# A transformer layer on eight cores: Strassen's scheme for the Q, K and V projections of two token blocks, and P's normalisation on another engine

## The diff under test

In units 1 to 6 the twelve items of blocks 3 and 4 are replaced by three groups (K, Q, V). A group takes the 2048 x 256 weights and the 1024 tokens as 2 x 2 blocks and forms the four results with seven products of half the depth (Strassen's scheme in Winograd's form). The token sums T1 to T4 are made once; the weight sums S1 to S4 are made by VectorE in each group. Partial results stay in PSUM: ScalarE copies a bank to another one, and later products are added there. Units 0 and 7 stay as they were. The sums take the room of the second weight buffer, so weights are held once and loaded as soon as the unit before has used them. The exponentials' buffers go from 8 to 6, those of the outputs from 4 to 2 and those of the rotation from 3 to 2. P is normalised by VectorE, in place, instead of ScalarE. The attention steps stand 53/16 quarters apart instead of 7/2.

```diff
+NG = 18
+QP = 2 * 112 + 6 * 106
...
+RAW_B = ("k0", "k1", "q1", "v0", "v1", "k2", "q2", "v2")
...
+def group(g):
+    u, n = divmod(g, 3)
+    return u + 1, "kqv"[n]
+GI = [28 * (g // 3 + 1) + 16 + 4 * (g % 3) for g in range(NG)]
+GQ = [unit_q(g // 3 + 1) + 64 + 14 * (g % 3) for g in range(NG)]
...
-S_KEY = [44 + (7 * s) // 2 + max(0, 16 - s // 4) for s in range(NSTEP)]
-T_KEY = [k + 5 for k in S_KEY]
+S_KEY = [44 + (7 * s) // 2 + max(0, 16 - s // 4) if s < 32 else
+         unit_q(s // 32) + 53 + (53 * (s % 32)) // 16 for s in range(NSTEP)]
+T_KEY = [k + 4 for k in S_KEY]
 G_KEY = [T_KEY[4 * g + 3] + (14 if g < 56 else 8) for g in range(NGRP)]
 V_KEY = [k + 4 for k in G_KEY]
-PAIR_LAST = [i for i in range(NPROJ) if item(i)[2] != "v" and item(i)[3] == 1]
...
+T_GA = table((6 * g + n, GQ[g] + k) for g in range(NG)
+             for n, k in enumerate((2, 4, 6, 8, 10, 14)))
+T_GS = table((4 * g + n, GQ[g] + k) for g in range(NG)
+             for n, k in enumerate((-1, 1, 2, 8)))
+T_GC = table((g, GQ[g] + 12) for g in range(NG))
+T_TT = table((n, 118 + 3 * n) for n in range(16))
...
-    wb = [[at(f"wb{j}{k}", [128, 4096], F16, 81920 + 24576 * j + 8192 * n)
-           for n, k in enumerate("kvq")] for j in range(2)]
+    wb = {k: at(f"wb{k}", [128, 4096], F16, 81920 + 8192 * n)
+          for n, k in enumerate("kvq")}
+    tb = {n: at(f"tb{n}", [128, 4096], F16, o) for n, o in
+          ((1, 106496), (2, 114688), (4, 122880), (3, 202752))}
+    sb1 = at("sb1", [128, 1024], F16, 194560)
+    sb2 = at("sb2", [128, 1024], F16, 200704)
+    vtg = at("vtg", [128, 512], F32, 218112)
+    u3g = at("u3g", [128, 512], F32, 186368)
...
+        def gr_a(kind, blk):
+            if blk == "S1":
+                return sb1[:, :].rearrange("p (k c) -> p k c", c=128)
+            if blk == "S2":
+                return sb2[:, :].rearrange("p (k c) -> p k c", c=128)
+            h, kh = {"A11": (0, 0), "A12": (0, 1), "A21": (1, 0),
+                     "A22": (1, 1), "S3": (1, 0), "S4": (0, 1)}[blk]
+            return wb[kind][:, :].rearrange(
+                "p (k h c) -> p k h c", h=2, c=128)[
+                :, 8 * kh:8 * kh + 8, h, :]
+        def gr_b(blk):
+            if blk[0] == "T":
+                return tb[int(blk[1])][:, :]
+            kh = int(blk[1]) - 1
+            return ln1T[2 + int(blk[2])][:, kh * 4096:(kh + 1) * 4096]
+        def gr_bank(which):
+            if which in "XV":
+                return ptr["XV".index(which)][:, :].bitcast(F32)
+            return pj_bank("YZ".index(which))
+        PRODS = (("X", "A11", "B11"), ("V", "S1", "T1"), ("Y", "S2", "T2"),
+                 ("X", "A12", "B21"), ("Z", "S3", "T3"), ("Y", "S4", "B22"),
+                 ("Z", "A22", "T4"))
+        def pe_group(tn, g, j):
+            u, kind = group(g)
+            p, hf = divmod(j, 2)
+            which, ablk_, bblk_ = PRODS[p]
+            if j == 0:
+                if g == 0:
+                    tn.wait_ge(fs["sTe0"], NT0)
+                    tn.wait_ge(fs["sTe1"], NT0)
+                    tn.wait_ge(fs["sTT"], 16)
+                else:
+                    tn.wait_ge(fs["sEv"], GI[g - 1] + 2)
+            if j == 2:
+                tn.wait_ge(fs["sGS"], 4 * g + 1)
+                if g >= 1:
+                    tn.wait_ge(fs["sGF"], 4 * (g - 1) + 2)
+            if j == 4:
+                tn.wait_ge(fs["sGF"], 4 * g + 1)
+                tn.wait_ge(fs["sGS"], 4 * g + 2)
+            if j == 8:
+                tn.wait_ge(fs["sGF"], 4 * g + 3)
+                tn.wait_ge(fs["sGS"], 4 * g + 3)
+            if j == 10:
+                tn.wait_ge(fs["sGS"], 4 * g + 4)
+            if j == 12:
+                tn.wait_ge(fs["sGF"], 4 * g + 4)
+            bank_, a, b = gr_bank(which), gr_a(kind, ablk_), gr_b(bblk_)
+            fresh = p < 2
+            ins = None
+            if kind == "v":
+                for tt in (2 * hf, 2 * hf + 1):
+                    for k in range(8):
+                        ins = tn.matmul(
+                            bank_[:, tt * 128:(tt + 1) * 128],
+                            b[:, k * 512 + tt * 128:k * 512 + tt * 128 + 128],
+                            a[:, k, :],
+                            start=(fresh and tt == 0 and k == 0), stop=(k == 7),
+                            skip_group_check=True)
+            else:
+                for k in range(4 * hf, 4 * hf + 4):
+                    ins = tn.matmul(bank_, a[:, k, :],
+                                    b[:, k * 512:(k + 1) * 512],
+                                    start=(fresh and k == 0), stop=(k == 7),
+                                    skip_group_check=True)
+            if j == 13:
+                ins.then_inc(fs["sItem"], 4)
+            elif hf == 1:
+                ins.then_inc(fs["sGP"], 1)
+        def gr_dst(g, b, h):
+            u, kind = group(g)
+            if kind == "v":
+                return vr[b][:, :].rearrange(
+                    "p (t h c) -> p t h c", h=2, c=128)[:, :, h, :]
+            r = PAIRS[u, b, kind]
+            return eb[r % 2][:, h * 512:(h + 1) * 512]
+        def gr_dst_free(e, g, b):
+            u, kind = group(g)
+            if kind == "v":
+                e.wait_ge(fs["sPV"], 8 * u)
+            else:
+                e.wait_ge(fs["sRope"], PAIRS[u, b, kind] - 1)
+        def gr_src(g, ap):
+            if group(g)[1] == "v":
+                return ap.rearrange("p (t c) -> p t c", c=128)
+            return ap
+        def act_group(sc, g, n):
+            u, kind = group(g)
+            x = SCALE if kind == "q" else 1.0
+            if n == 0:
+                sc.wait_ge(fs["sEv"], GI[g])
+                sc.wait_ge(fs["sGV"], 2 * g)
+                sc.wait_ge(fs["sGP"], 6 * g + 1)
+                sc.copy(gr_bank("Y"), gr_bank("X")).then_inc(fs["sGF"], 1)
+            elif n == 1:
+                sc.wait_ge(fs["sGP"], 6 * g + 2)
+                sc.activation(vtg[:], gr_bank("V"), AF.Copy, scale=x
+                              ).then_inc(fs["sGF"], 1)
+            elif n == 2:
+                sc.wait_ge(fs["sGP"], 6 * g + 3)
+                sc.copy(gr_bank("Z"), gr_bank("Y")).then_inc(fs["sGF"], 1)
+            elif n == 3:
+                gr_dst_free(sc, g, 3)
+                sc.wait_ge(fs["sGP"], 6 * g + 4)
+                sc.activation(gr_dst(g, 3, 0), gr_src(g, gr_bank("X")),
+                              AF.Copy, scale=x).then_inc(fs["sEv"], 2)
+            elif n == 4:
+                sc.wait_ge(fs["sGP"], 6 * g + 5)
+                sc.activation(u3g[:], gr_bank("Z"), AF.Copy, scale=x
+                              ).then_inc(fs["sGF"], 1)
+            else:
+                sc.wait_ge(fs["sItem"], GI[g] + 4)
+                sc.activation(gr_dst(g, 3, 1), gr_src(g, gr_bank("Z")),
+                              AF.Copy, scale=x).then_inc(fs["sEv"], 2)
+        def dve_gsum(v, n):
+            g, i = divmod(n, 4)
+            u, kind = group(g)
+            if i == 0:
+                ws = {"k": sWK, "v": sWV, "q": sWQ}[kind]
+                v.wait_ge(ws[u % 2], 64 * (u // 2 + 1))
+                if g >= 1:
+                    v.wait_ge(fs["sGP"], 6 * (g - 1) + 3)
+                v.tensor_add(gr_a(kind, "S1"), gr_a(kind, "A21"),
+                             gr_a(kind, "A22")).then_inc(fs["sGS"], 1)
+            elif i == 1:
+                v.wait_ge(fs["sGS"], 4 * g + 1)
+                v.tensor_sub(gr_a(kind, "S2"), gr_a(kind, "S1"),
+                             gr_a(kind, "A11")).then_inc(fs["sGS"], 1)
+            elif i == 2:
+                v.wait_ge(fs["sItem"], GI[g] - (GI[g] % 28 - 16))
+                v.tensor_sub(gr_a(kind, "S3"), gr_a(kind, "A11"),
+                             gr_a(kind, "A21")).then_inc(fs["sGS"], 1)
+            else:
+                v.wait_ge(fs["sGP"], 6 * g + 4)
+                v.wait_ge(fs["sGS"], 4 * g + 2)
+                v.tensor_sub(gr_a(kind, "S4"), gr_a(kind, "A12"),
+                             gr_a(kind, "S2")).then_inc(fs["sGS"], 1)
+        def dve_group(v, g):
+            u, kind = group(g)
+            gr_dst_free(v, g, 4)
+            v.wait_ge(fs["sGP"], 6 * g + 6)
+            v.wait_ge(fs["sGF"], 4 * g + 2)
+            if kind == "q":
+                v.scalar_tensor_tensor(gr_dst(g, 4, 0), gr_bank("Y"), SCALE,
+                                       vtg[:], OP.mult, OP.add
+                                       ).then_inc(fs["sGV"], 1)
+            else:
+                v.tensor_add(gr_dst(g, 4, 0), gr_src(g, gr_bank("Y")),
+                             gr_src(g, vtg[:])).then_inc(fs["sGV"], 1)
+            v.wait_ge(fs["sGF"], 4 * g + 4)
+            v.tensor_add(gr_dst(g, 4, 1), gr_src(g, u3g[:]), gr_src(g, vtg[:])
+                         ).then_inc(fs["sGV"], 1)
+        def dve_tt(v, n):
+            i, part = divmod(n, 4)
+            c = slice(part * 1024, part * 1024 + 1024)
+            o, x, y = (("T1", "B12", "B11"), ("T3", "B22", "B12"),
```

(150 more changed lines are left out.)

65 lines of the change are left out of this document (32 added, 33 removed).

## The computation

```python
def layer(x):                                   # x: 2 x 8192 x 2048, 16 heads of 128
    x = x + attn(layernorm(x)); x = x + ffn(layernorm(x)); return x
def attn(x):
    q, k, v = x @ Wq.T, x @ Wk.T, x @ Wv.T      # each 2048 x 2048, then 16 heads of 128
    q, k = rope(q), rope(k)
    # blocks of 512 queries see their own and the previous 512 keys,
    # masked to key > i and key <= i + 512
    p = softmax(where(mask, q @ k.T * 128 ** -0.5, -inf))
    return (p @ v) @ Wo.T
def ffn(x):
    d = gelu(fp16(x) @ W0.T + bias0)            # 2048 -> 8192
    return fp16(fp16(d) @ W1.T + bias1)         # 8192 -> 2048
```

## The kernel as it stood

| | before |
|---|---|
| time, median of 3 runs | 2780.72 us |
| time of the profiled execution | 2780.0 us |
| span in its trace, slowest core | 2778.4 us (cores 2765.3 to 2778.4) |
| TensorE busy | 2722.5 us (98%) |
| VectorE busy | 1562.0 us (56%) |
| ScalarE busy | 1018.8 us (37%) |
| normalisation of P, ScalarE, 128x512 f16 | 256 x 720 ns = 184.3 us |
| row maximum, VectorE, 128x512 from PSUM | 256 x 692 ns = 177.2 us |
| products of P's tile with a mask, VectorE, 128x512 f16 | 417 to 425 ns each |
| V's weights, from issue to landing | 12.1 us |
| granted TensorE clock, 240 to 960 us | 1.00 |

### Profiler output for the unedited kernel

One profiled execution on the slowest core, in us unless ns is written; L12 is line 12 of the kernel. 1 busy time (PEld: TensorE's weight loads), 2 busy tenths in 40 slices (PEclk: granted clock), 3 DMA queues, 4 the chain that ended last, 5 costly groups with the idle time before them and its releaser, 6 DMA issues.

```text
span 2778.4 us, 45487 instructions; the slowest of 8 cores (2765.3 to 2778.4 us)
## 1 busy us (share of the span) xinstructions
PE 2722.5 (98%) x15362; PEld 1424.8 (51%) x15362; DVE 1562.0 (56%) x2989; ACT 1018.8 (37%) x1820; POOL 153.9 (6%) x272
## 2 busy tenths in 40 slices
PE   5899999999999999999999999999999999999999
PEld 3566666666666654444444444444444444444444
DVE  5755555555555554455555655555555456655555
ACT  5756666566565642223222222222211111111111
POOL 1100000000000000000000000000000000010000
PEclk9999999999999999999999999999999999999999
DMA  9482534525345787897777666777469667977665
GB/s 250 138 127 51 95 59 81 92 49 92 61 78 103 137 206 218 236 248 161 157 152 150 149 138 140 161 170 163 123 177 222 181 165 195 244 178 198 162 172 178
DMA packets 280615, 420.73 MB, mean 151 GB/s; under 512 B 182596, under 2 KB 223556, under 8 KB 259396
## 3 DMA queue, kind: packets, MB, share of 16 engines
q0 software_dynamic: 40384, 176.18, 34.3%
q1 hardware_dynamic: 235652, 224.86, 29.3%
q10 hardware_dynamic: 4352, 16.78, 1.8%
HBM read 417.75 MB, written 92.27 MB: 184 GB/s over the span
## 4 chain that ended last, share of the span: by engine, by line
PE 88%; DMA 7%; SPq 1%; DVE 1%; issue 1%; ACT 1%; DVEq 0%; ACTq 0%; POOLq 0%
PE pk L798 27%; PE pk L842 24%; PE pk L369 16%; PE pk L361 9%; PE ptr L842 4%; PE pk L393 3%; DMA l_sp<-lnb 3%; PE pk L447 3%; DMA pt<-pb 2%; SPq L697 1%; DMA xb<-x_ctx 1%; PE pk L419 1%; PE pk L422 1%; DMA y_sp<-yb 1%; DMA yb<-x_ctx 1%
## 5 line engine op out<-in xcount | busy, mean ns | idle before, releaser
L798 PE MATMUL pk<-xop,w0r 128*128 128x512 f16 x2048 | 473.7, 379 | 2.8 <-ACT ts L1206 2.8
L842 PE MATMUL pk<-w1s,aq 128*128 128x512 f16 x2048 | 465.7, 379 | 0.0
L798 PE MATMUL pk<-xop,w0s 128*128 128x512 f16 x1536 | 362.8, 379 | 0.0
L798 PEld LDWEIGHTS pk<-xop,w0r 128*128 128x128 f16 x2048 | 200.3, 98 | 244.8 <-issue 3.7
L842 PEld LDWEIGHTS pk<-w1s,aq 128*128 128x128 f16 x2048 | 200.4, 98 | 241.6
L508 ACT ACTIVATE pb<-pk,sm 128x512 f16<-128x512 f32 x256 | 175.8, 687 | 204.1 <-DVE sm L605 203.5
L842 PE MATMUL pk<-w1s,as 128*128 128x512 f16 x1024 | 244.5, 379 | 0.8 <-DVE as L931 0.8
L798 PEld LDWEIGHTS pk<-xop,w0s 128*128 128x128 f16 x1536 | 150.3, 98 | 181.2
L393 PE MATMUL pk<-wo,oT 128*128 128x512 f16 x1024 | 226.8, 382 | 2.3 <-DVE yb L635 2.3
L524 ACT ACTIVATE pb<-pb,sm 128x512 f16<-128x512 f16 x256 | 184.3, 720 | 99.4 <-DVE sm L613 99.2
L605 DVE TENSOR_REDUCE sm<-pk 128x1 f32<-128x512 f32 x256 | 177.2, 692 | 27.9 <-DVE pk L600 2.2
(11 more groups left out here) (100 smaller groups left out, 3440.7 us busy)
## 6 DMA issues: line engine op xcount, KB each, us to landing
w0r<-w_l POOLq DMA_DIRECT2D x64, 1024.0 KB, 15.0
aq<-g_sp SPq DMA_DIRECT2D x40, 1280.0 KB, 7.5
g_sp<-gst SPq DMA_DIRECT2D x64, 640.0 KB, 5.1
w1s<-w_l POOLq DMA_DIRECT2D x64, 512.0 KB, 11.6
aq<-g_sp SPq DMA_DIRECT2D x32, 960.0 KB, 5.7
xb<-x_ctx POOLq DMA_DIRECT2D x16, 1024.0 KB, 8.7
yb<-x_ctx SPq DMA_DIRECT2D x16, 1024.0 KB, 7.3
y_sp<-yb SPq DMA_DIRECT2D x16, 1024.0 KB, 10.4
```

Source lines behind the costliest of these rows:

```text
L798: ins = tn.matmul(bank(u, which), lhs[:, k, :], xblk(tp, rhs_blk)[:, k * 512:(k + 1) * 512], start=(first and k == 0), stop=(k == 7), skip ...
L842: ins = tn.matmul(f2_bank(u, which), alhs(u, lblk, k), w1blk(p0 + k, bblk), start=(first and k == 0), stop=(last and k == nk - 1), skip_gr ...
```

## Expected

The prediction took TensorE's stream as the bound, busy 120.00 us of 120. From 2781 us it took 29 saved and added 12 (10 of new waits, 2 for V's weights): 2764 us, range 2748 to 2795.

## Measured

The edit cost 2.6% of the run time.

| | before | after |
|---|---|---|
| median of all executions | 2780.68 us | 2860.0 us |
| ratio, 95% interval | | 1.0261 (1.0225 to 1.0297) |
| time of the profiled execution | 2780.0 us | 2866.85 us |
| cores' spans in it | 2765.3 to 2778.4 us | 2818.0 to 2865.3 us |

The change made the kernel slower by 2.6%.

A forecast was written before the change was run, and what follows sets the result against it.

The forecast's parts named there:

- That TensorE's stream gets 29 us shorter: In the K, Q and V groups, fewer or cheaper matmuls save TensorE 20.7 us (K, Q) and 8.5 us (V), together 29 us.
- VectorE at some 85% of a unit: In a unit of some 115 us, sums, evictions and normalisations add 26 us to VectorE's about 67, or some 85%.
- Neither becomes the bound: In the units, VectorE and ScalarE stay below TensorE; 54 bank hand-overs and VectorE's lag cost 10 us of new TensorE waits.
- The hand-overs through ScalarE: Each group hands a PSUM bank to ScalarE and back three times, with about two quarters (1.9 us) of slack.
- strongest way to a slower kernel: ScalarE hands each bank back 1.2 us late, 65 us in all, about 2816 us; slower by over 2% had chance 0.04.
- V's late weights (2 us): V's single weight buffer is refilled just before the unpaired last unit, with under 8 us to spare: 2 us.

## Afterwards

### Why the prediction was wrong

The forecast was 2764 us within 2748 to 2795; 2860 was measured. The main cause: TensorE, which before the change did not wait at all in a unit of the least hit core, now waits 9.2 us in each of the six units with groups (55 us in all), 48 of them for VectorE, which is behind with rotations, sums, masks and P's normalisation. With the rotations of the groups' K and Q done on 64 of their 1024 columns, and nothing else changed, the waits fell to 2.4 us a unit and the least hit core from 2818.0 to 2767.0 us, for 2765.3 before the change. The smaller buffers were not put back by themselves, but in the stretch read closely VectorE paused for 0.17 us in 9.4, so it was not held by them. A second loss, of some 20 us and on some cores only, lies behind the units (last point).

Point by point:

- **That TensorE's stream gets 29 us shorter: right to some 4 us.** The forecast had 4.9 us a unit less, from 0.216, 0.109 and 0.056 us a matmul of 512, 256 and 128 columns. TensorE's busy time in a unit was 115.00 us before and 110.6 to 110.9 in every variant with groups, 4.1 to 4.4 us less, 25 to 26 in six. The 128-column matmuls, each with its own weights, do cost 0.056 us.
- **VectorE at some 85% of a unit: too high.** The forecast's own terms, 93 us in a unit of 115, make 81%. It was busy 86.4 us of 120 in a unit, 72%. The normalisation takes 0.35 us, not the 0.42 that bounded it. The Trainium skill (VectorE: DVE Perf Modes, "The perf-mode tier table") lets an operation with one source tensor run in faster modes than one with two. The trace agrees in direction: 0.35 us beside 0.42 for the mask's product on the same 128x512 f16.
- **"Neither becomes the bound": only 10 us of new TensorE waits were put on VectorE's lag and on the hand-overs of PSUM banks together. This is the step that failed.** The runs show 55 us. The step went by an average over the unit. The work isn't spread: in the 52 us that hold the three groups VectorE was busy 41.72 us (80%), with stretches of 9 us without a pause, just where TensorE needs the weight sum S4 within two quarters (1.9 us). In one such place S4 could begin at 517.4 us, began at 520.55 behind a rotation and a normalisation, and TensorE stood for 2.00 us. Putting the second rotation of each group four quarters later brought back only 12 us and made other results late. Taking the normalisation off VectorE (32 x 0.35 us a unit) brought back 30 us on the least hit core, while the kernel before, given the same normalisation on VectorE, loses only 9 us: what the added work costs depends here on what else is due in the same stretch.
- **The hand-overs through ScalarE: not the cost.** Banks that ScalarE hands back late were the forecast's strongest way to a slower kernel, at 65 us. TensorE waited 1.1 us a unit for ScalarE, and no more when ScalarE got 20 us of work a unit on top.
- **The clock was left out.** Some of the waits of 2 to 3 us are followed by a stretch of about 3 us at the lower level, 1.2 GHz: the granted clock was 0.91 over the 20 us from 400 to 420 us on the slowest core, which cost 1.8 us; the least hit core had four such falls in the six units, some 7 us. With the normalisation back on ScalarE the least hit core had two, with the later rotation none.

```profile
400.00:420.00 20.00, 16.65 (x92) 7.98 (x91) 15.49 (x34) 6.90 (x15) 2.13 (x4) 0.91 0.67 93
```

- **V's late weights (2 us): right in size on most cores, too small on some.** TensorE waited 0.6 to 2.0 us for them on five cores, 5.4 us on one and not at all on two. With the normalisation back on ScalarE it was 4.7 to 6.8 us on six of the eight.
- **The forecast had one path for all cores, but the slowest of eight sets the time.** Spans were 13 us apart before and 47 after, 14 of these by a lower clock of two cores. On three cores of eight P's DMA transposes were caught between two large loads (the fourth part of Wo, 2 MB, and block 2's outputs, 1.8 MB) that had moved from 17 to 20 us apart to 13 to 14. Their issue took up to 13.6 us each for 1.2, and TensorE waited 19 to 22 us. With the rotations cut short the kernel took 1.0091 times (1.0061 to 1.0121) the time before; with the fourth part of Wo also loaded ahead of the small load of block 1's outputs it took 0.9999 times (0.9949 to 1.005). That the later place of attention in the last unit moved the loads together is argued from the timetable (the small load ahead of Wo's part waits for attention's outputs); it wasn't tried by itself. Nor is it known why three cores were hit and the others, with the same spacing, were not.

The sum, to the first matmul of the output projection on the least hit core, is 50.6 us: 7.9 us up to the first scores step of the six units, where the 16 token sums stand on VectorE (3.5 of them are new waits for VectorE); 46.5 us over the six, of which 6.9 belong to the timetable's different start and 55 + 7 - 25 = 37 to waits, half clock and saving, which leaves 3 us unnamed; and 3.8 us less from there to the output projection. The medians lie 79 us apart; the 27 us beyond the 53 of the least hit core are the slowest core's.

### What to carry to other kernels

Price work that moves to an idle engine by the stretch where it lands, and by the deadline of each result there, not by the engine's share of the span. When TensorE is always busy, every result that another engine makes between two of its products has a deadline; count what stands ahead of it in that engine's order. After a change of timetable look at large loads and DMA transposes that have come closer together, on all cores, since the slowest sets the time.

### What was not expected of the hardware

- SyncE's instruction for a DMA transpose of a 128x512 f16 tile, 1.2 us undisturbed, took 10 to 16 us on some cores when a 2 MB and a 1.8 MB load were issued on GpSimd's queue 13 to 14 us apart. It hit 9 of the 24 cores of the three kernels where most cores have that spacing, 1 of 8 at about 15 us, and none of the 16 with 25 us or more. The Trainium skill (DMA: Bandwidth & Descriptors, "Queues, rings and completion order") has each DMA engine take turns between queues by the packet. In a disturbed stretch here (core 7 of the kernel with the groups' rotations cut short) a single packet of the 1.8 MB load took 12.0 us, where the median is 0.54 us and none took over 2.5 us on core 1 of the kernel before, so turns alone don't tell the length.
- Two of eight cores had a granted clock of 0.81 for some 160 us in four of the eight profiled executions, each of another kernel, on a neighbouring pair each time: from 102 us on cores 4 and 5 (the kernel after), from 97 on 0 and 1, from 902 on 6 and 7, from 1000 on 4 and 5. Where it fell in the first unit, that unit took some 14 us longer. It does not seem to come with the change: in four of thirteen executions of the kernel before, such a pair had a mean granted clock of 0.985 to 0.988, for some 0.997 on most other cores, and took 2788 to 2804 us. The cause stays open.
- An operation of VectorE can end later than the next one starts: the normalisation takes 0.35 us, and the next operation started 0.27 us after its start (520.28 and 520.55 us in the timeline of the kernel after). So distances between starts, and not durations, say what such an operation costs in a full stretch.
